# Layer norm, local attention and an int8 gated network on 8 cores: another order of the front, and a third room for gate/up weights

**Profile.** How to read it: one execution, slowest core, us unless ns; L and a number is a source line. 1 busy time by engine, 2 the same in 40 slices (tenths; PEclk the granted TensorE clock), 3 DMA queues, 4 the chain that set the end, 5 groups by cost and what they waited for, 6 DMA issues and landing times.

```text
span 2970.7 us, 40882 instructions; the slowest of 8 cores (2958.1 to 2970.7 us)
## 1 busy us (share of the span) xinstructions
PE 2899.2 (98%) x14496; PEld 1314.3 (44%) x14496; DVE 2679.1 (90%) x2606; ACT 2121.5 (71%) x2115; POOL 476.5 (16%) x680
## 2 busy tenths in 40 slices
PE   6899999999999999999999999999999999999999
PEld 2344444444444444444444444444444444444444
DVE  4899999999999999999999999999999999999812
ACT  5778889898899889988887888885554554555411
POOL 0011111111111111111111111112222222222210
PEclk9999999999999999999999999999999999999999
DMA  8766558777766677766665666679889989999876
GB/s 235 234 179 183 139 153 202 186 185 175 174 166 165 152 177 171 172 143 146 142 155 126 156 147 155 147 201 276 241 269 325 263 247 333 272 260 288 267 211 205
DMA packets 242439, 595.77 MB, mean 201 GB/s; under 512 B 19648, under 2 KB 111808, under 8 KB 226752
## 3 DMA queue, kind: packets, MB, share of 16 engines
q0 software_dynamic: 97056, 400.09, 53.3%
q1 hardware_dynamic: 144464, 192.97, 20.9%
q10 hardware_dynamic: 720, 0.10, 0.0%
HBM read 225.05 MB, written 83.89 MB: 104 GB/s over the span
## 4 chain that ended last, share of the span: by engine, by line
PE 81%; DVE 7%; DMA 5%; issue 4%; ACT 3%; SPq 0%; DVEq 0%; POOL 0%; ACTq 0%; POOLq 0%
PE pb L1059 25%; PE pb L1023 25%; PE pb L1025 25%; PE pb L1093 3%; PE pb L1073 2%; DMA wring<-wd_pk 2%; ACT E_b L656 1%; DVE E_b L839 1%; DVE E_b L830 1%; PE pb L1016 1%; DMA fin<-s_d 1%; DVE bst L716 1%; DVE z L847 1%; DMA fuse_d<-gs 1%; DVE z L856 1%
## 5 line engine op out<-in xcount | busy, mean ns | idle before, releaser
L1023 PE MATMUL pb<-xn,wring 128*128 128x512 bf16 x4096 | 1559.2, 381 | 6.8 <-DMA wring<-wgu_pk 4.3
L1025 PE MATMUL pb<-xn,wring 128*128 128x512 bf16 x4096 | 1558.6, 381 | 0.0
L656 ACT ACTIVATE E_b<-E_b 128x4096 bf16<-128x4096 bf16 x256 | 924.2, 3610 | 27.3 <-DVE E_b L839 26.6
L1023 PEld LDWEIGHTS pb<-xn,wring 128*128 128x128 bf16 x4096 | 401.6, 98 | 499.0 <-issue 57.6
L1025 PEld LDWEIGHTS pb<-xn,wring 128*128 128x128 bf16 x4096 | 401.9, 98 | 447.7 <-issue 5.5
L830 DVE TENSOR_TENSOR E_b<-qkv 128x4096 bf16<-128x4096 bf16 x256 | 584.9, 2285 | 11.1 <-PE pb L1093 10.6
L839 DVE TENSOR_TENSOR E_b<-E_b,smax 128x4096 bf16<-128x4096 bf16 x256 | 584.7, 2284 | 0.1
L887 DVE TENSOR_TENSOR E_b<-E_b,u_b 128x4096 bf16<-128x4096 bf16 x256 | 584.7, 2284 | 0.1
L1059 PE MATMUL pb<-xn,wring 128*128 128x512 bf16 x2320 | 517.8, 379 | 3.1 <-DMA wring<-wd_pk 3.1
L1059 PE MATMUL pb<-xn,wqkv_b 128*128 128x512 bf16 x1776 | 397.2, 379 | 2.8 <-ACT us L621 1.6
L847 DVE TENSOR_TENSOR z<-E_b 128x2048 bf16<-128x2048 bf16 x256 | 312.1, 1219 | 75.9 <-ACT E_b L656 75.9
(11 more groups left out here) (69 smaller groups left out, 1732.4 us busy)
## 6 DMA issues: line engine op xcount, KB each, us to landing
E_b<-E_b POOLq DMA_DIRECT2D x328, 512.0 KB, 5.7
wring<-wgu_pk POOLq DMA_DIRECT2D x88, 1024.0 KB, 5.7
wring<-wd_pk POOLq DMA_DIRECT2D x145, 512.0 KB, 6.7
wqkv_b<-wd_pk POOLq DMA_DIRECT2D x111, 512.0 KB, 7.0
fuse_d<-gs SPq DMA_DIRECT2D x128, 256.0 KB, 4.9
xn<-fuse_d SPq DMA_DIRECT2D x16, 2048.0 KB, 13.9
qkv<-qkv_d SPq DMA_DIRECT2D x124, 256.0 KB, 6.9
qkv_d<-fin SPq DMA_DIRECT2D x48, 512.0 KB, 5.2
```

What stands on the lines that cost most here:

```text
L656: e.activation(ev, ev, AF.Exp)._wait_ge(v_msub, t + 1).then_inc(a_exp, 1)
L1023: e.matmul(pb[2 * (u % 2)][:, 0:TT], wring[:, w + c * 128:w + (c + 1) * 128], rv, start=(c == 0), stop=(c == CH - 1))
L1025: o = e.matmul(pb[2 * (u % 2) + 1][:, 0:TT], wring[:, w + (CH + c) * 128:w + (CH + c + 1) * 128], rv, start=(c == 0), stop=(c == CH - 1))
```

**Starting point.**

| what | value |
|---|---|
| median of three runs | 2973.59 us (2971.07 to 2976.24) |
| the profiled execution: its own time, its span | 2972.25 us, 2970.7 us |
| spans of the 8 cores | 2958.1 to 2970.7 us |
| PE (TensorE matmul) busy | 2899.2 us, 98% |
| DVE (VectorE) busy | 2679.1 us, 90% |
| ACT (ScalarE) busy | 2121.5 us, 71% |
| share of the chain that ended last | PE 81%, DVE 7%, DMA 5%, issue 4%, ACT 3% |
| one gate/up matmul (L1023, L1025), mean | 381 ns |
| one multiply, subtract or weighting of a group (L830, L839, L887), mean | 2285, 2284, 2284 ns |
| first gate/up matmul begins at | 29.48 us |

**Computes.**

```python
xn = layernorm(x)                                   # x: 4 x 4096 x 2048, fp32
# attention inside one token, over its 32 heads of 64 (32 x 32 scores for each d)
q, k, v = split(einsum('nlck,cki->nlci', xn.reshape(N, L, 32, 64), Wqkv) + bqkv)
scores = einsum('nlcd,nled->nldce', q, k) / 8
ctx = einsum('nldcm,nlcd->nldm', softmax(scores), v)
s = einsum('nlck,ko->nlco', ctx.transpose(0, 1, 3, 2), Wout) + bout
# feed forward, int8 weights 2048 x 8192 (gate, up) and 8192 x 2048 (down)
h = silu((xn @ w_gate) * s_gate) * ((xn @ w_up) * s_up)
y = x + s * silu((h @ w_down) * s_down)
```

**Modification.** q and k (chunks 0 to 31 of the first tile) are evicted by ScalarE and VectorE in turn; v (chunks 32 to 47) by ScalarE alone, in two banks, at 1.4 steps each. Attention begins at step 40. x of parts 4 to 7 and 9 lands in parts of `xn` not used yet, with statistics of parts 4 and 5 between the evictions; transposes and chunks are at two fixed phases of a group. The first half (256 tokens) of unit 0 goes ahead of the fourth part's transposes. `wring` has three rooms, the ring of down weights nine, the scratch of the dynamic DMAs has 8192 bytes, and 16 blocks (12 before) are begun with tile 0 alone.

```diff
-NBH = 12
-MB = 24
+NBH = 16
+MB = 28
+NW = 3
-G0 = 60
-PITCH = [(0, 22.3), (560, 21.9), (2448, 22.7), (4096, 23.4)]
+WGU_WHEN = [None, None, 0, 1] + [WGU_END[k - NW] for k in range(4, N_WGU)]
+G0 = 40
+PITCH = [(0, 24.0), (640, 21.9), (2448, 22.6), (4096, 23.3)]
...
-def ln_step(ti):
-    k = ti - 4
-    return L_0 + L_D * k if k < 4 else STEPS * NBH + 12 + 40 * (k - 4)
+def tr_step(v, phase):
+    i = v - 16
+    return base(LN_G + i // 2) + phase[i % 2]
...
-def chunk_step(X):
-    return STEPS * Q_SLOT + 13 * (X - N_X)
-NRING = 7
+CHUNK_T = 26
+PH = (-3, 8)
+PHE = (-9, 11)
+def chunk_step(X, phase=PH):
+    i = X - N_X
+    return base(CHUNK_T + i // 2) + phase[i % 2]
+NRING = 9
...
-LN_T = table(LAST, lambda ti: ln_step(ti) + 14, range(4, 16))
-TR_T = table(LAST, lambda v: ln_step(v // 4) + TR_0 + TR_D * (v % 4), range(16, 64))
-TRE_T = table(LAST, lambda v: ln_step(v // 4) + TR_0 + 2 + TR_D * (v % 4), range(16, 64))
+LN_T = table(LAST, lambda ti: base(2 * (ti - 5) + LN_G) - 8 if ti > 5 else 30 + 4 * (ti - 4), range(4, 16))
+TR_T = table(LAST, lambda v: tr_step(v, PH), range(16, 64))
+TRE_T = table(LAST, lambda v: tr_step(v, PHE), range(16, 64))
+X_T = table(LAST, lambda ti: base(4 if ti == 9 else 8 if ti == 11 else 2 * (ti - 6)) + 20, range(7, 16))
...
-Q_STEP = [int(Q_0 + x / Q_RATE) for x in range(N_X)]
+N_QK = 32
+Q_STEP = [int(Q_0 + x / Q_RATE) for x in range(N_QK)] + [31 + 7 * i // 5 for i in range(N_X - N_QK)]
+def q_bank(x):
+    return 4 + (x % 4 if x < N_QK else x % 2)
...
-    nc = bass.Bass("TRN2", target_bir_lowering=False)
+    nc = bass.Bass("TRN2", target_bir_lowering=False, dynamic_dma_scratch_size=8192)
...
-        wring = sb("wring", [128, 2 * 4096], BF16)
+        wring = sb("wring", [128, NW * 4096], BF16)
...
+            if ti < 8:
+                return xn_f32[:, ti * 2048:(ti + 1) * 2048]
+            if ti == 9:
+                return xn_f32[:, 6 * 2048:7 * 2048]
...
 # sync_engine: x of parts 4 and 5 ahead of the spills, store_fuse(0) behind them
-            for ti in range(4):
+            for ti in range(6):
                 load_x(ti)
...
 # vector_engine
+            for i in range(N_QK // 2):
+                evict_q(2 * i + 1)
+                if i % 4 != 3:
+                    j = i // 4 * 3 + i % 4
+                    stats_part(4 + j // 6, j % 6)
             k_high(0, 0)
             k_low(0, 0)
+            apply_norm(4)
             q_max(0, 0)
...
+                if t % 2 == (LN_G + 1) % 2 and 4 < (t - LN_G + 1) // 2 + 4 < 16:
+                    apply_norm((t - LN_G + 1) // 2 + 4)
+                if t % 2 == LN_G % 2 and 6 <= (t - LN_G) // 2 + 5 < 16:
+                    stats((t - LN_G) // 2 + 5)
...
 # tensor_engine
-            for ti in range(4):
+            for ti in range(3):
                 transpose(ti)
+            e.wait_ge(d_w[0], 16)
+            e.wait_ge(a_xt, 4)
+            e.wait_ge(v_xt, 4)
+            for c in range(CH):
+                gate_up(0, c, 0, 256)
+            transpose(3)
...
 # gpsimd_engine: k of slices 0 and 1 is loaded here, and no longer by SyncE
+                if S == STEPS:
+                    load_k_first(0)
+                    load_k_first(1)
-                if S == STEPS * (NU - 6):
+                if S == STEPS * (NU - 8):
                     for b in range(3):
                         load_wd(b)
```

More of the change, by code:

```diff
@@ L200, with q_evicted @@
 PROJ_T = table(LAST, proj_step, PROJ_AT)
-LN_T = table(LAST, lambda ti: ln_step(ti) + 14, range(4, 16))
-TR_T = table(LAST, lambda v: ln_step(v // 4) + TR_0 + TR_D * (v % 4), range(16, 64))
-TRE_T = table(LAST, lambda v: ln_step(v // 4) + TR_0 + 2 + TR_D * (v % 4), range(16, 64))
+LN_T = table(LAST, lambda ti: base(2 * (ti - 5) + LN_G) - 8 if ti > 5 else 30 + 4 * (ti - 4), range(4, 16))
+TR_T = table(LAST, lambda v: tr_step(v, PH), range(16, 64))
+TRE_T = table(LAST, lambda v: tr_step(v, PHE), range(16, 64))
+X_T = table(LAST, lambda ti: base(4 if ti == 9 else 8 if ti == 11 else 2 * (ti - 6)) + 20, range(7, 16))
 Q_0 = 4
 Q_RATE = 1.25
-Q_STEP = [int(Q_0 + x / Q_RATE) for x in range(N_X)]
+N_QK = 32
+Q_STEP = [int(Q_0 + x / Q_RATE) for x in range(N_QK)] + [31 + 7 * i // 5 for i in range(N_X - N_QK)]
 Q_T = table(LAST, lambda x: Q_STEP[x], range(N_X))
-QE_T = table(LAST, lambda x: Q_STEP[x] + 1, range(0, N_X, 2))
+QE_T = table(LAST, lambda x: Q_STEP[x] + 1, [x for x in range(N_X) if x % 2 == 0 or x >= N_QK])
+def q_bank(x):
+    return 4 + (x % 4 if x < N_QK else x % 2)
+def q_evicted(x):
+    return ("v", (x + 1) // 2) if x % 2 and x < N_QK else ("a", x // 2 + 1 if x < N_QK else N_QK // 2 + x - N_QK + 1)
 CH_T = table(LAST, chunk_step, range(N_X, 4 * N_X))
-CHE_T = table(LAST, lambda X: chunk_step(X) + 2, range(N_X, 4 * N_X))
+CHE_T = table(LAST, lambda X: chunk_step(X, PHE), range(N_X, 4 * N_X))
+SPILL_T = table(LAST, lambda X: chunk_step(X) + 8, range(N_X + 3, 4 * N_X, 4))
 def build_program():
-    nc = bass.Bass("TRN2", target_bir_lowering=False)
+    nc = bass.Bass("TRN2", target_bir_lowering=False, dynamic_dma_scratch_size=8192)
     x_tm = nc.dram_tensor("x_tm", [NTOK, D], F32, kind="ExternalInput").ap()
@@ L273, in build_program @@
         e_f32 = E_b[:].bitcast(F32)
+        xn_f32 = xn[:].bitcast(F32)
         fin_bf = fin[:].bitcast(BF16)
@@ L283, in x_room, with x_landed, xnb @@
                 return e_f32[:, ti * 2048:(ti + 1) * 2048]
+            if ti < 8:
+                return xn_f32[:, ti * 2048:(ti + 1) * 2048]
+            if ti == 9:
+                return xn_f32[:, 6 * 2048:7 * 2048]
             return fin[:, 2048:4096] if ti % 2 == 0 else e_f32[:, 5 * 2048:6 * 2048]
+        def x_landed(ti):
+            return d_x[ti if ti < 10 else 10 + ti % 2], 16 * (1 if ti < 10 else (ti - 10) // 2 + 1)
+        def xnb(ti):
+            if 4 <= ti < 8:
+                return E_b[:, 5 * 4096 + ti % 2 * 2048:5 * 4096 + (ti % 2 + 1) * 2048]
+            return stage[ti % 2]
         N7 = 1
@@ L298, in dn4, with wd_slot @@
             return (gs if gr % 2 == 0 else us)[:, :]
+        def wd_slot(b):
+            return (b + 6) % NRING
         def wd_room(b):
-            r = (b + 4) % NRING
-            return wring[:, r * 2048:(r + 1) * 2048] if r < 4 else wqkv_b[:, (r - 4) * 2048:(r - 3) * 2048]
+            r = wd_slot(b)
+            if r >= 6:
+                return wqkv_b[:, (r - 6) * 2048:(r - 5) * 2048]
+            o = (N_WGU - NW + r // 2) % NW * 4096 + r % 2 * 2048
+            return wring[:, o:o + 2048]
         d_small = sem("d_small")
@@ L306, in build_program @@
         d_wout = sem("d_wout")
-        d_x = [sem(f"d_x{i}") for i in range(6)]
-        d_w = [sem(f"d_w{i}") for i in range(2)]
+        d_x = [sem(f"d_x{i}") for i in range(12)]
+        d_xh = sem("d_xh")
+        d_w = [sem(f"d_w{i}") for i in range(NW)]
         d_wd = [sem(f"d_wd{i}") for i in range(NRING)]
         d_fst = [sem(f"d_fst{i}") for i in range(2)]
+        d_k0 = [sem(f"d_k0{i}") for i in range(2)]
         d_v = sem("d_v")
@@ L379, in load_x @@
                 if ti == 4:
+                    e.wait_ge(d_w[0], 16)
+                if ti == 5:
+                    e.wait_ge(d_wqkv, 16)
+                if ti == 8:
                     e.wait_ge(d_st[2], st_count(2, 11))
                     e.wait_ge(d_st[3], st_count(3, 11))
-                if ti >= 6:
-                    e.wait_ge(v_xn, ti - 5)
-                r = ti if ti < 4 else 4 + ti % 2
-                e.dma_start(out=x_room(ti), in_=x_tm[ti * 128:(ti + 1) * 128, :]).then_inc(d_x[r], 16)
+                if ti == 9:
+                    e.wait_ge(v_xn, 3)
+                if ti == 11:
+                    e.wait_ge(p_t, 32)
+                if ti >= 10:
+                    e.wait_ge(v_xn, ti - 5)
+                rows = x_tm[ti * 128:(ti + 1) * 128, :]
+                if ti == 0:
+                    e.dma_start(out=x_room(0)[:, 0:1024], in_=rows[:, 0:1024]).then_inc(d_x[0], 16)
+                    e.dma_start(out=x_room(0)[:, 1024:2048], in_=rows[:, 1024:2048]).then_inc(d_xh, 16)
+                    return
+                e.dma_start(out=x_room(ti), in_=rows).then_inc(x_landed(ti)[0], 16)
             def spill(f):
@@ L390, in spill @@
                 if tt == 0:
-                    e.wait_ge(a_q, 2 * (f + 1))
-                    e.wait_ge(v_q, 2 * (f + 1))
+                    e.wait_ge(a_q, 2 * (f + 1) if f < 8 else 16 + 4 * (f - 7))
+                    e.wait_ge(v_q, min(2 * (f + 1), 16))
                 else:
@@ L407, in load_k @@
                                 in_=qkv_d[s, :, 0:1024].rearrange("(w p) j -> p w j", w=2)).then_inc(signal, 16)
[L409 to L413, removed]
             def load_v_first():
@@ L495, in sync_engine @@
                 spill(f)
-                if f == 3:
-                    load_k_first()
+            store_fuse(0)
             load_v_first()
-            load_x(4)
-            load_x(5)
+            load_x(6)
             n_sub = n_v = 2
@@ L503, in sync_engine @@
```

(104 more changed lines are left out.)

42 lines of the change are left out of this document (9 added, 33 removed).

**Effect.** Faster: a run takes 0.93% less time than it did.

The changed kernel took 2947.92 us (median; 2944.15 to 2948.41) against 2974.88 us in the runs of the kernel before beside it: ratio 0.9907, 95% interval 0.9888 to 0.9927, about 27 us less. Executions in which the cores of a die showed a lower granted clock and took longer are left out of every range and ratio here.

A forecast was written before the change was run, and what follows sets the result against it. TensorE was taken to set the end outside the front and, in it, to wait on evictions delayed by a full VectorE. Gains of about 5, 2.6, 9, 3 and 1 us, about 20 us in sum, gave 2953 us, range 2937 to 2970.

The forecast's parts named there:

- VectorE bounds the front, and TensorE waits through ScalarE's evictions: Front: full VectorE makes ScalarE's evictions late; about 9 of 17.5 us of TensorE's waits for evicted transposes come back.
- The pitch: Early groups of attention in the front: distance widened from 22.3 to 24 steps, with no gain of its own stated.
- The transposes' places: Front: each transpose gets a fixed place beside the exponentials, with no gain of its own stated.
- Early x and v: Before 120 us: about 5 of 7.6 us of TensorE's waiting for ScalarE's evictions of q, k and v come back.
- Weights: Before 120 us: TensorE's 2.6 us of waiting for gate/up weights come back.
- The clock: 60 to 70 and 90 to 100 us: some 3 of 4.7 us lost to a lower granted clock come back.
- The half unit ahead of the fourth part's transposes: Front: half unit placed ahead of the fourth transpose gains about 1 us, as that transpose then comes later.
- The other side: Front: smaller scratch or crowding delays q and k; 28 us of new waits against 20 saved, 2982 us; slower 0.08.

**Why the prediction was right in sum and wrong in its terms.**

The change was predicted at 2953 us, 2937 to 2970; it took 2947.92 us, 0.9907 of the time before. The main cause is that TensorE reaches unit 40 of 256, the end of the front, on average 35.4 us sooner (408.3 to 372.9 us), because VectorE, busy for 98 to 99% of the time from 100 to 350 us in both kernels, starts attention 18.9 us sooner (88.79 to 69.85 us) and has 15.1 us less work ahead of that unit (352.24 to 337.14 us, on the slowest cores). 9.7 us are given back in the down projection. The agreement of the sum is in part luck: the front won 15 us more than the 20 us I had given the whole change, and 10 of them went again at a place to which I had given nothing.

- **VectorE bounds the front, and TensorE waits through ScalarE's evictions.** The mechanism held: waits for evicted transposes fell from 17.5 to 3.4 us in 120 to 600 us. I had mis-sized it as 9 us back. I argued that VectorE stays nearly full and some lag remains. It stays nearly full, but a full VectorE is no lag if it starts sooner and has less to do. 15.8 of the 18.0 us of idle time that it lost lay ahead of its first multiply; of the work, 5.1 us are evictions of v given to ScalarE, and the rest is one group of attention that now comes after the front. I had no term for either. In the changed kernel TensorE is as full as VectorE behind the first multiply (296.58 and 297.19 of 303.65 us), so no more than about 7 us are left to win there by relieving VectorE.
- **The pitch.** I had named it and taken no term from it. With the pitch of 22.3 steps put back alone, VectorE began 29 multiplies ahead of unit 40 instead of 27 and had 17.7 us more work there (9.4 us for each group), unit 40 came 21.8 us later, and the kernel gave up about 25 us by its timed runs, 15 us by cores 0 to 3 of its profile. One of these two groups only offsets the earlier start: the kernel before had 28 multiplies ahead of unit 40.
- **The transposes' places.** I gave them no price. With one eviction of each two moved from ahead of to behind the exponential, 13 waits for 21.0 us appeared on one core, VectorE idled 26.0 us more and about 22 us were lost.
- **Early x and v.** I expected 5 of the 7.6 us of waiting for q, k and v; that wait gave only 1.6 us (6.0 us are left). The parts count elsewhere, in when VectorE can begin attention. With v shared with VectorE again, the first multiply came 9.2 us later and the kernel gave up about 10 us, 5.1 us of it VectorE's own work. With x of parts 4 and 5 late, the first multiply came 5.9 us later, TensorE stood once for 12.9 us for the normalised part, and 13 us were lost; some of that stall comes from where this variant puts the normalisation.
- **Weights.** The 2.6 us went as said. The third room is worth more than that: with two rooms on the new order 10.2 us of waits for weights showed on one core up to 2000 us, and the kernel was 7 to 11 us longer. That the faster front asks for weights sooner is the likely reason and was not shown apart.
- **The clock.** I gave it back 3 of 4.7 us. Up to unit 40 the mean granted clock went from 0.97 to 1.00 and matmul busy time from 351.29 to 338.49 us, 12.8 us for nearly the same matmuls (1819 and 1843): I had priced two stretches of 10 us (0.67 and 0.66) and there were more, among them 210 to 220 us at 0.74. The Trainium skill, "TensorE: Matmul & The Clock Gate", section "What's actually happening", says that an idle engine is taken to 1.2 GHz and a busy one returned to 2.4 GHz; the trace agrees in that the low stretches follow waits (5.66 us ending at 59.47 us, 3.74 us ending at 215.77 us) and fade when the waits do.
- **The half unit ahead of the fourth part's transposes.** I gave it 1 us. The first eviction of unit 0 began at 40.65 us, 42.56 us before. It was not tried alone.
- **The other side.** I feared that the smaller scratch or crowding would make the early groups late. The front showed nothing of it: the first group began 18.9 us sooner. The step that failed is that I put the risk there and none in the down projection. There the projections now wait for the adding DMA, 7.2 us on the slowest core where it was 0.3 us, 5.6 us in the mean. At each of these waits that DMA had taken 19.2 to 22.9 us to land and the plan left it about 18 us. The default scratch and old rings left these waits as they were (5.6 us in the mean), and with the groups of the down projection begun 8 to 15 steps sooner 3.9 us remained, most of it at the second switch of the tile instead of the first and third, and no time was won.

The parts undone one by one give up 13 (x), 10 (v), 15 to 25 (pitch), 22 (order of evictions) and 7 to 11 us (third room), 67 to 81 us in sum for a change worth 27 us. They are links of one chain and not shares of a gain, and none of them can be read as its own worth on top of the kernel before.

**What to carry to other kernels.**

Where one engine is full through a stretch and others wait in program order, count its work up to a mark that every variant must pass, and its idle time ahead of that mark. The two add up to the time of the mark by definition; what helps is to see which of them an edit moves. With v shared again it was 5.1 us of work and 5.6 us of idle time, with the old pitch 17.7 and 2.5 us, with the evictions' order changed 0.5 and 26.0 us. Ask also when the full engine can start: here 18.9 of 33.1 us came from that.

Work moved out of such a stretch is worth it only if the next one has room. With the old pitch, two groups more ahead of the mark cost 21.8 us there, and the stretch up to the last unit of gate/up, with two groups fewer, was only 2.9 us shorter. Look at the far end as well, since shifting a whole schedule by some steps moves it against fixed events there.

**What the runs showed of the hardware that was not expected.**

An order of two instructions in ScalarE's queue, an eviction ahead of or behind an exponential of 3.6 us, is worth about 22 us over 24 places, though 13 steps (5.5 us) stood between the transpose that is evicted and the next one in the same bank. In the down projection the DMA engines were at a share of 1.03 to 1.11 around the first switch of the tile, and of the adding DMAs of 512 KB issued there on core 1 three took 15.4, 22.2 and 18.1 us to land (5.6 us in the median over the whole kernel). The kernel before has such landing times (19.0, 21.3 and 16.2 us) at its own switch. A plan with 41 steps, about 18 us, between the issue and the use of such a DMA has room for it nearly everywhere, and none there.
